# Fewer lookups in the first block, lookups by quarters, and masks of two chunks by one compare

### What is the reference?

```python
e = jnp.stack([tbl_0[ids[:, 0]], ..., tbl_26[ids[:, 26]]], axis=1)      # (2048, 27, 128)
dot = jnp.einsum('bnd,bmd->bnm', e, e)
z = dot.reshape(2048, 27 * 27)[:, tri]                                  # i < j: 351 columns
h = jnp.concatenate([z, dense_ctx], axis=1)                             # (2048, 367)
h = jnp.maximum(h @ W_top1 + b_top1, 0.0)                               # 512
h = jnp.maximum(h @ W_top2 + b_top2, 0.0)                               # 256
y = h @ W_top3                                                          # (2048, 1), fp32
```

### What does the change do?

1. Block 0 looks up only the first `NO_FIRST` = 7 features; the other four (`LATE`) are gathered for its two tiles as a fifth group each (264 indirect DMAs instead of 256). Tables 7 to 10 are loaded later, the weights after all tables, and `split_lo` of tables 8 to 10 moves into unit 0 and 1 of block 0.
2. Lookups are dealt out by quarters: units of a block get 6, 6, 6, 6, 5, 5, 5, 5 of the 44. `split_z` goes to unit 3, one chunk after every second quarter; layer 1 becomes one quarter of its outputs in each of units 3 to 6; `split_h1` goes to units 5 and 7, layer 2 to unit 7, layer 3 to unit 0 of the next block.
3. The last block has no MLP in its units. The MLPs of blocks 6 and 7 follow it. SyncE stores both halves of the last dot products first, then loads both back, then stores the outputs of block 6.
4. The two compares of a quarter become one `tensor_tensor` compare of 125x512, in which ids and row numbers are both broadcast.

```diff
+NO_FIRST = 7
+LATE = ONEHOT[NO_FIRST:]
...
+PARTS_UNTIL = [6, 12, 18, 24, 29, 34, 39, NO * PARTS]
+SPLIT_Z_AT, LAYER1_AT, SPLIT_H1_AT, LAYER2_AT, LAYER3_AT = 3, (3, 4, 5, 6), (5, 7), 7, 0
+GROUPS_AT = {0: [0], 1: [1], 2: [2], 3: [3, 4]}
+FIRST_GROUPS_AT = {1: 0, 2: 1, 3: 2, 5: 3, 6: 4}
...
-            for f in range(IDB_RING, STAGES):
+            for f in range(IDB_RING, NO_FIRST):
                 load_table(f)
-            load_idb(0, 4)
+                load_idb(0, f)
+            for f in range(NO_FIRST, NO):
+                load_table(f)
+                load_idb(1, f - NO_FIRST)
             load_weights()
-            load_table(7)
-            load_idb(0, 5)
...
+            for q in range(TILES):
                 sp.wait_ge(dots_ps_empty, UNITS * LAST + UNITS_TILE * (q + 1))
                 store_dots(LAST, q * P * half, dots[:, LAST % 2, q * half:(q + 1) * half], NQ // TILES,
-                           last_out)
-                sp.wait_ge(last_out, 16 * QUAD * (q + 1))
+                           last_out[q])
+            load_dense(LAST)
+            for q in range(TILES):
+                sp.wait_ge(last_out[q], 16 * QUAD)
                 load_z(LAST, q * P * half, slice(q * P, (q + 1) * P), NQ // TILES,
                        z_in if q == 0 else last_z_in)
+            store_y(LAST - 1)
...
-                    for c in range(PART):
-                        at = h * PART + c
-                        made = nc.vector.tensor_scalar(mask[0:VP, n % MASK_RING, c, :],
-                                                       idb[0:VP, k % IDB_RING, :],
-                                                       cmp[0:VP, at:at + 1], None, ALU.is_equal)
-                    made.then_inc(mask_ready, 1)
+                shape = [VP, PART, BLK]
+                nc.vector.tensor_tensor(
+                    mask[0:VP, n % MASK_RING, :, :],
+                    idb[0:VP, k % IDB_RING, :].rearrange("p (o b) -> p o b", o=1).broadcast_to(shape),
+                    cmp[0:VP, h * PART:(h + 1) * PART].rearrange("p (c o) -> p c o", o=1).broadcast_to(shape),
+                    ALU.is_equal).then_inc(mask_ready, 1)
...
+                        for i, (f, h) in enumerate(unit_parts(u)):
+                            masks(b + 1, f, h)
+                            if b == 0 and h == PARTS - 1 and NO_FIRST + 1 + f < NO:
+                                split_lo(NO_FIRST + 1 + f)
+                            if b > 0 and u == SPLIT_Z_AT and i % 2 == 1:
+                                split_z(b - 1, i // 2)
+                            if b > 0 and i == 1 and u in SPLIT_H1_AT:
+                                split_h1(b - 1, SPLIT_H1_AT.index(u))
...
+                    if 0 < b < LAST:
+                        if u in LAYER1_AT:
+                            layer1(b - 1, LAYER1_AT.index(u))
+                        if u == LAYER2_AT:
                             layer2(b - 1)
...
+            for b in (LAST - 1, LAST):
+                for m in range(M1):
+                    layer1(b, m)
+                layer2(b)
+                layer3(b)
```

More of the change, by code:

```diff
@@ L39 @@
 IDB_RING = 4
[L41 to L44, removed]
+GROUP = 4
+NGR = NG // GROUP
+NGR_FIRST = NGR + len(LATE) // GROUP
 SLOTS = GATHERED + ONEHOT
@@ L50, with looked_up, pairs, lookup @@
 RING = 5
-def ring_uses(n):
-    return sum(len(GROUPS[k % NGR]) for k in range(n % RING, n + 1, RING))
+def looked_up(b):
+    return NO if b > 0 else NO_FIRST
+def pairs(b):
+    return (looked_up(b) + 1) // 2
+def lookup(b, f):
+    return f if b == 0 else NO_FIRST + NO * (b - 1) + f
+def pair(b, v):
+    return v if b == 0 else pairs(0) + pairs(1) * (b - 1) + v
+def groups(t):
+    return NGR if t >= TILES else NGR_FIRST
+def group(t, g):
+    return NGR_FIRST * min(t, TILES) + NGR * max(t - TILES, 0) + g
+def group_slot(g):
+    return GROUP * g if g < NGR else NG + NO_FIRST
 UNIT_Q = 8
@@ L174, in build @@
         dots_out = [sem(f"dots_out{k}") for k in range(2)]
-        last_out = sem("last_out")
+        last_out = [sem(f"last_out{q}") for q in range(TILES)]
         z_in = [sem(f"z_in{c}") for c in range(3)]
@@ L196, in load_idb @@
             def load_idb(b, f):
-                n = NO * b + f
+                n = lookup(b, f)
                 if n >= IDB_RING:
@@ L290, in _ @@
                     load_z(b - 1, 0, slice(0, BLK), NQ, z_in)
+                if b < LAST:
+                    load_idb(b + 1, 5)
+                if b >= 2:
+                    store_y(b - 2)
                 if b < LAST:
@@ L340, in empty_onehot @@
             def empty_onehot(b, v):
[L341 to L345, removed]
+                a, z = 2 * v, min(2 * v + 2, looked_up(b))
+                act.wait_ge(mask_used, PARTS * lookup(b, z))
+                nc.scalar.copy(samples[b % 2][:, :, NG + a:NG + z],
+                               onehot_ps[:, pair(b, v) % 2, 0:(z - a) * BLK].rearrange(
                                    "p (k b) -> p b k", k=z - a)
@@ L443, in _, with masks @@
                             relu2(b - 1)
[L444 to L449, removed]
+            for b in (LAST - 1, LAST):
+                for k in range(M1 // 2):
+                    relu1(b, k)
+                relu2(b)
+                empty_y(b)
         @block.vector
         def _(dve):
-            def masks(b, f, parts=range(PARTS)):
-                k = NO * b + f
-                if 0 in parts:
+            def masks(b, f, h):
+                k = lookup(b, f)
+                if h == 0:
@@ L516, in _ @@
             dve.wait_ge(cmp_ready, 1)
[L518 to L525, removed]
+            for f in range(NO_FIRST):
+                for h in range(PARTS):
+                    if f == 0 and h == PARTS - 1:
+                        split_lo(0)
+                    if h == PARTS - 1:
+                        split_lo(f + 1)
+                    masks(0, f, h)
             for b in range(BLOCKS):
-                at = layer_units(b)
                 for u in range(UNITS):
-                    halves = [k for k in range(M1 // 2) if b > 0 and u == at["split_h1"][k]]
                     if b < LAST:
[L532 to L540, removed]
+                        for i, (f, h) in enumerate(unit_parts(u)):
[6 more added lines that the diff above has]
+                                split_h1(b - 1, SPLIT_H1_AT.index(u))
                     if b == 0 and u == 4:
@@ L544, in _, with onehot @@
                         split_w2_lo()
[L545 to L549, removed]
+            for b in (LAST - 1, LAST):
+                for c in range(3):
+                    split_z(b, c)
+                for k in range(M1 // 2):
+                    split_h1(b, k)
         @block.tensor
         def _(pe):
-            def onehot(b, f):
-                n = NPO * b + f // 2
-                if f % 2 == 0 and n >= 2:
+            def onehot(b, f, h):
+                n = pair(b, f // 2)
+                if f % 2 == 0 and h == 0 and n >= 2:
@@ L556, in onehot @@
                     pe.wait_ge(onehot_ps_empty, n - 1)
+                if b == 0 and h == 0:
+                    pe.wait_ge(lo_ready, f + 1)
+                if b == 1 and h == 0 and f >= NO_FIRST:
+                    pe.wait_ge(lo_ready, f + 1)
                 out = onehot_ps[:, n % 2, f % 2 * BLK:(f % 2 + 1) * BLK]
-                for h in range(PARTS):
-                    k = PARTS * (NO * b + f) + h
-                    pe.wait_ge(mask_ready, k + 1)
-                    for c in range(PART):
-                        at = h * PART + c
-                        nc.tensor.matmul(out, tab_hi[0:VP, f, at, :], mask[0:VP, k % MASK_RING, c, :],
-                                         start=(at == 0), stop=False)
-                        done = nc.tensor.matmul(out, tab_lo[0:VP, f, at, :], mask[0:VP, k % MASK_RING, c, :],
-                                                start=False, stop=(at == CHUNKS - 1))
-                    done.then_inc(mask_used, 1)
+                k = PARTS * lookup(b, f) + h
@@ new lines, in onehot @@
+                pe.wait_ge(mask_ready, k + 1)
+                for c in range(PART):
+                    at = h * PART + c
+                    nc.tensor.matmul(out, tab_hi[0:VP, f, at, :], mask[0:VP, k % MASK_RING, c, :],
+                                     start=(at == 0), stop=False)
+                    done = nc.tensor.matmul(out, tab_lo[0:VP, f, at, :], mask[0:VP, k % MASK_RING, c, :],
+                                            start=False, stop=(at == CHUNKS - 1))
+                done.then_inc(mask_used, 1)
@@ L702 @@
     arrays = {
-        "ids_gather": ids.reshape(NT, P, FEATURES)[:, :, GATHERED].transpose(1, 0, 2).reshape(P, -1),
+        "ids_gather": _np.stack([ids[t * P:(t + 1) * P, SLOTS[group_slot(g) + i]] for t in range(NT)
+                                 for g in range(groups(t)) for i in range(GROUP)], axis=1),
         "ids_onehot": ids[:, ONEHOT].T,
```

190 lines of the change are left out of this document (84 added, 106 removed).

### What did one profiled run look like?

One profiled execution on the slowest core, in us unless ns is written; L12 is line 12 of the kernel. 1 busy time (PEld: TensorE's weight loads), 2 busy tenths in 40 slices (PEclk: granted clock), 3 DMA queues, 4 the chain that ended last, 5 costly groups with the idle time before them and its releaser, 6 DMA issues.

```text
span 419.2 us, 14322 instructions
## 1 busy us (share of the span) xinstructions
PE 359.4 (86%) x6272; PEld 321.1 (77%) x6272; DVE 259.1 (62%) x789; ACT 121.6 (29%) x235; POOL 248.4 (59%) x263
## 2 busy tenths in 40 slices
PE   0871879969999999999999989999999999959137
PEld 0861768868889888998899879988898889849136
DVE  4781988768885488547864778557854885321021
ACT  2331422343223322242223322332234222323102
POOL 5777536777777677766775767766767676300000
PEclk9995899989999999999999999999999999978759
DMA  7999323325743473328532744367334752230320
GB/s 191 262 229 238 105 65 85 100 73 138 154 111 79 93 183 97 84 65 189 108 87 70 159 130 97 71 144 137 90 72 110 169 105 60 58 93 2 67 58 0
DMA packets 59535, 46.38 MB, mean 111 GB/s; under 512 B 38435, under 2 KB 53634, under 8 KB 59473
## 3 DMA queue, kind: packets, MB, share of 16 engines
q1 hardware_dynamic: 51281, 28.68, 29.9%
q0 software_dynamic: 8192, 16.79, 16.8%
HBM read 38.36 MB, written 7.09 MB: 108 GB/s over the span
## 4 chain that ended last, share of the span: by engine, by line
PE 73%; DVE 9%; DMA 9%; issue 3%; SPq 3%; ACT 1%; POOL 1%; DVEq 0%; POOLq 0%
PE onehot_ps L563 25%; PE onehot_ps L565 17%; PE dots_ps L591 10%; DVE mask L463 6%; PE tile_ps L575 5%; PE mlp_ps L597 5%; PE mlp_ps L598 5%; PE mlp_ps L599 5%; DMA idb<-ids_onehot 3%; DMA dots_dram<-dots 2%; DMA rows<-tbl,idx 2%; PE mlp_ps L633 2%; SPq L241 2%; DVE z_lo L502 1%; SPq L250 1%
## 5 line engine op out<-in xcount | busy, mean ns | idle before, releaser
L328 POOL DMA_INDIRECT rows<-tbl,idx x256 | 247.7, 967 | 111.9 <-issue 67.5
L463 DVE TENSOR_SCALAR mask<-idb,cmp 125x256 fp32r<-125x256 int32 x704 | 216.1, 378 | 83.2 <-PE onehot_ps L565 69.8
L563 PE MATMUL onehot_ps<-mask,tab_hi 125*128 125x256 f32 x704 | 198.4, 315 | 34.3 <-DVE mask L463 23.8
L565 PE MATMUL onehot_ps<-mask,tab_lo 125*128 125x256 f32 x704 | 182.5, 288 | 0.0
L563 PEld LDWEIGHTS onehot_ps<-mask,tab_hi 125*128 125x128 f32 x704 | 137.5, 195 | 51.8 <-issue 25.8
L565 PEld LDWEIGHTS onehot_ps<-mask,tab_lo 125*128 125x128 f32 x704 | 138.5, 197 | 0.0
L344 ACT COPY emb<-onehot_ps 128x512 f32<-128x512 f32 (+1 forms) x48 | 31.8, 662 | 124.7 <-PE onehot_ps L565 124.7
L591 PE MATMUL dots_ps<-emb 128*27 128x27 f32 x4096 | 54.0, 192 | 5.0 <-issue 3.4
L591 PEld LDWEIGHTS dots_ps<-emb 128*27 128x27 f32 x4096 | 44.6, 104 | 17.3 <-issue 15.0
L354 ACT COPY emb<-tile_ps 128x512 f32<-128x512 f32 x64 | 37.5, 585 | 45.2 <-PE tile_ps L575 45.2
L597 PE MATMUL mlp_ps<-z_hi,w_hi 125*128 125x256 f32 (+1 forms) x96 | 30.0, 313 | 16.4 <-DVE z_lo L502 16.3
(11 more groups left out here) (30 smaller groups left out, 156.1 us busy)
## 6 DMA issues: line engine op xcount, KB each, us to landing
idb<-ids_onehot SPq DMA_DIRECT2D x88, 128.0 KB
dots_dram<-dots SPq DMA_DIRECT2D x28, 216.0 KB
emb<-tbl SPq DMA_DIRECT2D x11, 448.0 KB
rows<-tbl,idx POOLq DMA_INDIRECT x256
zT<-dots_dram SPq DMA_DIRECT2D x14, 117.0 KB
dots_dram<-dots SPq DMA_DIRECT2D x8, 108.0 KB, 2.4
zT<-dots_dram SPq DMA_DIRECT2D x7, 104.0 KB
emb<-tbl SPq DMA_DIRECT2D x11, 52.0 KB
```

The source lines that it names most:

```text
L328: nc.gpsimd.indirect_dma_start(rows[:, n % RING, i, :], None, tables[GATHERED[r]][:, :], bass.IndirectOffsetOnAxis(idx[:, t * NG + r:t * N ...
L463: made = nc.vector.tensor_scalar(mask[0:VP, n % MASK_RING, c, :], idb[0:VP, k % IDB_RING, :], cmp[0:VP, at:at + 1], None, ALU.is_equal)
L563: nc.tensor.matmul(out, tab_hi[0:VP, f, at, :], mask[0:VP, k % MASK_RING, c, :], start=(at == 0), stop=False)
L565: done = nc.tensor.matmul(out, tab_lo[0:VP, f, at, :], mask[0:VP, k % MASK_RING, c, :], start=False, stop=(at == CHUNKS - 1))
```

### How fast was the old version?

| | us |
|---|---|
| median of 3 runs | 423.28 (421.43 to 425.06) |
| profiled execution | 421.02 |
| its span in the trace | 419.2 |

### What did the forecast say?

POOL's 264 gathers were taken to bound the kernel: last landing at 3.85 + 264 x (1.25 + d) + 2, then 29.5 us to the end, 392 with d = 0.10; plus 3 gives 395 us, range 378 to 414.

### Faster or slower?

New time over old: 0.9355, so faster.

The changed kernel takes 396.25 us (394.8 to 397.31, 4 runs) against 423.69 before: a ratio of 0.9355, 95% interval 0.9299 to 0.9411. The profiled execution has a span of 393.5 against 419.2.

What follows compares the result with a forecast made beforehand.

Steps and rivals of the forecast that it cites:

- in block 0 until about 56: Block 0: TensorE waits for POOL's groups 8 and 9 until about 56 us, whether dots began at 37 or 50.
- the sign that was named: Head: dot products should start before 45 us.
- the formula without delays: Head and block 0: POOL starts at 3.85 us, 1.25 a gather, so group n is issued by 3.85 + 5.0(n+1).
- The landing of 2 us: End of the gathers: 2 us for the last one to land, taken from 1.8 for the tail's stores.
- The mean delay d: Every gather: compares hold it up by 0.10 us on the mean, bounds 0.01 and 0.28.
- the 1.03 to 1.07 us that were named as a sign: Gathers: their mean time should be 1.03 to 1.07 us instead of 0.957.
- I leave 2 us of waits: TensorE's own pace is about 43 a block: Middle blocks: quarters shrink TensorE's 3 us of mask waits to 2, leaving its pace at about 43 us a block.
- POOL's 43.2: Six middle blocks: POOL's gathers set the pace, at 43.2 us a block.
- The sign that was to tell: Middle: if POOL still waits for ring room, the prediction is wrong and TensorE or VectorE is the bound.
- 46 was the tail: Tail: 46 us instead of 52.7, since POOL's pace reaches into it.
- the first rival: Whole kernel: gathers not held up, TensorE sets the pace; last block's units 9.5 us, then 24.5; time 380; chance 0.20.
- the prediction's formula: Whole kernel: the end is 365.4 + 264d us, 392 with d = 0.10.

Runs made afterwards that it cites:

- e4: Changed kernel with one gather instead of four in every group after the first five, the rest left out; span 385.6 us in one profiled execution.
- e1: Changed kernel with masks made as before, by two one-input compares of 125x256 to a quarter; 385.59 us, ratio 0.9153.
- e5: Changed kernel with one of a quarter's two chunks compared and one gather of four issued after the first five groups; span 364.7 us, one execution.
- e10: Kernel of e9 with masks handed over and given back chunk by chunk, a ring of eight chunks; 373.62 us, ratio 0.8833.
- e8: Changed kernel with a ring of four mask quarters instead of three, and of four gathered groups instead of five; 388.43 us, ratio 0.9179.
- e9: Changed kernel with one-input compares as before the change, a ring of four mask quarters and four gathered groups; 375.99 us, ratio 0.8908.
- e6: Changed kernel with the tail of before: MLP of block 6 in the last block's units, SyncE's old order; 408.21 us, ratio 0.9715.
- e3: Changed kernel with only one of a quarter's two chunks compared, the other's mask set once at the start; span 382.5 us, one execution.

### Why was the prediction right, and where not?

The time, 395 against 396.25, was right, and so was the sign of each part. The way to it was right only in part: that the total fits is luck, for two errors of 7 us cancel.

**Head and block 0: right in the time, in part in the way.** Block 1 starts at 88.0, forecast 87, and POOL runs without a stop up to it, as forecast. But TensorE's waits for rows are not where the prediction had them, in block 0 until about 56. Of 11.7 us, 9.3 come before the first dots, and of the 2.4 in block 0 the longest is the 1.50 at 78.76. The dots start at 46.57, not 37 (nor before 45, the sign that was named). The rows that they wait for are issued by 38.6, where the formula without delays has 3.85 + 5.0 x 6 = 33.85, and land 7 us after that. The landing of 2 us was taken from the tail's stores; the loaded head takes 6 to 7. As TensorE waits for POOL again at 78.76 and at 95.19, little of this delay can have reached block 1. e4 bounds what POOL costs up to there: with most gathers gone, block 1 starts at 82.0, 6 us earlier.

**The compare: right.** 692 ns, no gain for VectorE, a price at POOL. The mean delay d was 0.10 and came out as 1.015 + 0.305 - 1.25 = 0.07 (so gathers missed the 1.03 to 1.07 us that were named as a sign). In blocks 2 to 6 (gathers of 993 ns) it is 0.05, in the first 45.5 us (1116 ns) 0.17. The rule of the Trainium skill that was weighed (SBUF — State Buffer, Who interferes with whom) agrees with these runs in its first sentence, that an operation with two SBUF inputs contends with a GpSimd read; that what is held up in a gather is a read, no run shows. Its inference that `tensor_tensor` does not stall descriptors does not fit, as e1 and the changed kernel differ in the compare alone and have gathers of 956 and 1015 ns.

**The middle: wrong.** The step that failed is "I leave 2 us of waits: TensorE's own pace is about 43 a block", below POOL's 43.2. TensorE's pace is 44.4 (44.3 even with most gathers gone, e4), above POOL's 32 x (0.998 + 0.305) = 41.7. I had the work about right, 41.4 after taking 3 us of waits from 44.4 (e5 has 41.4, e10's blocks 2 to 6 have 40.4), but quarters did not shrink the waits: 44.4 is again 3 or more over that. e8 shows why, 2 us a block for one more place in the ring. That three places are now late a little in every unit, where before they were late in three of eight, is my reading of the timelines and was not tried by itself. So the two bounds were taken in the wrong order, each wrong by about 1.5 us a block. The sign that was to tell, POOL waiting for ring room, did not show it: POOL has no such wait, and yet does not pace these blocks, because it still issues gathers ahead.

**The tail: wrong in the same way.** 46 was the tail of a kernel that waits for POOL to its last tile. With POOL ahead, it is the first rival's 34, and that came out as 38.9. From the last copy of dots to the end it is 23.7 (forecast 24.5). What was missing is in TensorE's timeline of the last block:

```profile
360.84 1.37 PE L620 MATMUL dots_ps<-emb 128*27 128x27 f32 x128 [0.75 <-issue]
364.67 1.72 PE L620 MATMUL dots_ps<-emb 128*27 128x27 f32 x128 [2.46 <-issue]
368.67 0.77 PE L620 MATMUL dots_ps<-emb 128*27 128x27 f32 x46 [2.29 <-issue]
```

TensorE stops three times, 5.5 us in all, for nothing that the profile names, between runs of 128 dot products without other work. I had 1.6 for all stops. The stops come at the same places of TensorE's program in e1, e4, e5 and e9: after 210, 338 and 466 of the block's 512 dot products, 128 apart. Around the second and the third, the profile has one packet each on the DMA queue that carries instructions (packets, MB, share of 16 engines; in the windows 361.9 to 362.1 and 366.2 to 366.4 us):

```profile
q8 instruction: 1, 0.02, 42.2%
...
q8 instruction: 1, 0.02, 29.1%
```

TensorE goes on at 364.67 and 368.67, 2.3 to 2.7 us later. Waiting for the next stretch of the program would fit; no run tried it. During the second stop TensorE's granted clock falls to 0.50, for 10 us:

```profile
354.60:363.20 8.60, 6.86 (x360) 5.21 (x359) 1.44 (x4) 4.84 (x11) 0.00 (x0) 1.00 0.42 93
363.20:373.30 10.10, 6.35 (x192) 6.16 (x193) 0.72 (x2) 1.02 (x3) 0.00 (x0) 0.50 0.44 69
373.30:393.50 20.20, 15.67 (x112) 12.76 (x110) 4.92 (x10) 5.01 (x10) 0.00 (x0) 1.00 0.14 31
```

**The sum.** +1 at block 1, +7.4 in six blocks (266.6 for 259.2), -7.1 in the tail: 393.5 instead of 392. In e8, where POOL does pace the kernel, the prediction's formula gives 365.4 + 264 x 0.075 = 385.2 for a measured 387.1, and its tail of 46 is 45.3.

By stages, in spans: without the compare (e1) the head and block 0 gain 16.2 (100.1 to 83.9), the six blocks 4.0 (266.4 to 262.4) and the tail 14.6 (52.7 to 38.1); the compare takes 9.1 back. Of the tail's gain e6 shows 11.2 for the order. No run undid the head's order or the quarters by themselves, so that those two gains come from them is argued from the stages.

### What carries over to other kernels?

When two engines' paces lie within a few per cent of each other, forecast both and take the difference as unknown: which of them binds changes what the rest costs, as the tail here. An engine that is busy only 59% can be nearly the bound if its instructions have gaps between them; count start to start, and take the mean from the stage in question, for here the head's gathers raise it. That an engine never waits does not make it the bound: it may be working ahead. Fewer and longer instructions are no gain by themselves: ask what the longer one holds while it runs, and how late it hands its buffer over.

### What was not expected of the hardware?

Halving the compare (e3, mean 427 ns) did not halve the gathers' delay: 1004 ns against 1015, and 956 with one-input compares, of which there are twice as many. In the head, the delayed gathers of the changed kernel take the same time again and again: of the first 23, ten are late by more than 0.2 us, and eight of these take 1.42 to 1.47 instead of 0.95. POOL's and VectorE's timelines there:

```profile
26.98 1.43 POOL L352 DMA_INDIRECT rows<-tbl,idx  x1 [0.30 <-issue]
28.71 1.43 POOL L352 DMA_INDIRECT rows<-tbl,idx  x1 [0.30 <-issue]
30.45 0.95 POOL L352 DMA_INDIRECT rows<-tbl,idx  x1 [0.30 <-issue]
31.70 1.43 POOL L352 DMA_INDIRECT rows<-tbl,idx  x1 [0.30 <-issue]
...
26.38 1.21 DVE L500 TENSOR_TENSOR tab_lo<-emb,tab_hi 125x1024 fp32r<-125x1024 f32 x1
28.03 2.50 DVE L492 TENSOR_TENSOR mask<-idb,cmp 125x512 fp32r<-125x512 int32 x4 [0.44 <-PE onehot_ps L594]
30.45 1.26 DVE L500 TENSOR_TENSOR tab_lo<-emb,tab_hi 125x1024 fp32r<-125x1024 f32 x1
31.63 1.88 DVE L492 TENSOR_TENSOR mask<-idb,cmp 125x512 fp32r<-125x512 int32 x3
```

The prediction's reading of the old trace fits these rows: the gather at 26.98 starts inside a table's subtraction, with 0.61 us of it left, and is 0.48 late; the one at 30.45 starts with a subtraction and is not late; those at 28.71 and 31.70 start inside a row of compares. Of the ten late gathers, five start inside a subtraction and five inside a compare, so in these 23 the compare accounts for only half of the late ones. The equal delays say that POOL and VectorE do seem to fall into step, only not always into one that costs nothing; no run took the phase by itself.
